# A block-attention and recurrent layer on one core: the slots of the attention loop re-ordered, and its transposes split into two row halves

## The chip, the cores and the metric

The kernel runs on one core of a Trainium2 chip. The time is device microseconds from start to end of one execution, as the median of several. Besides, one execution was recorded by the hardware profiler; all rows shown come from it. PE is TensorE (matrix products and transposes), PEld its loads of stationary operands, DVE VectorE, ACT ScalarE, POOL GpSimd, SP SyncE, which issues the DMAs here.

## The reference

The input is 8 images of 256 channels and 64 x 64 pixels. The first half of the layer is block attention, the second a gated recurrence over the 4096 pixels of an image.

```
x = x + attention(layernorm_over_channels(x)) @ w_out + b_out
    8 heads of 32; queries in blocks of 8 x 8 pixels (64 queries),
    keys and values in windows of 14 x 14 (196 keys) around each block
    logits = q * 32**-0.5 . k + relative bias by row + by column; outside the image masked
    softmax over the 196 keys, times v
t = t + recurrence(layernorm(t)):
    i, f, g, o gates of x_t and h;  c = h * c + i * g;  h = o * tanh(c)
```

Everything is fp32.

## The kernel before

The attention half works in *rows*: a row is a strip of 8 pixel lines of one image (512 pixels, 8 blocks), and there are 64. Each row has 8 *units*, numbered u: two neighbouring blocks ("duo", 2 x 64 = 128 queries) by four of the eight heads. For one unit the path is this.

1. `scores` (L535): TensorE multiplies queries by keys, eight products of 64 x 64 stationary and 196 moving columns (two instructions each), into the two banks from `S_BANK`. There is one such pair of banks for all units, so scores of u + 1 wait for the exponentials of u (`p_ready`).
2. `largest` (L940): VectorE takes the maximum of 196.
3. `weigh` (L807): ScalarE takes four exponentials with their sums.
4. `invert_sums` (L947): VectorE's reciprocal; `divide_probs` (L1157): GpSimd multiplies the probabilities by it.
5. `turn_probs` (L551): TensorE transposes the probabilities, 128 queries by 196 keys for each of four heads, in two key halves of 98: eight transposes, one key half to each of two banks from `PT_BANK`.
6. `keep_turned` (L817 on ScalarE, L953 on VectorE): each engine copies one of these banks to SBUF.
7. `weigh_values` (L560): TensorE multiplies by the values, 32 small products, into `O_BANK`; `keep_result` (L958) copies that after two units.

Around this stand the other works of a row, done for neighbouring rows: the layer norm ahead of attention (`sum1`, `mean1`, `centre1`, `square1`, `var1`, `floor1`, `invert1`, `spread1`, `scale1`) for the row three later (`far`); the projections `keys`, `values`, `queries` for the row two later (`ahead`); `relate` and `place_relative`, which make the relative bias, and `place_queries`, for the next row (`after`); `output` and `residual` for the row before (`before`); and the second layer norm (`sum2` to `scale2`) for the row two before (`past`). Their results go through the two banks `MISC_A` and `MISC_B` and the statistics bank `STAT_BANK`, and the semaphores that free those banks are waited for where the next user begins.

No planner orders this: every engine has its order written out by hand, in its own `step(n)`, as eight *slots*, one for each unit. Before the change a slot of TensorE is: scores of u, a piece of other work, the values product of the unit three earlier, mostly another piece of other work, the transposes of the unit two earlier. `all_rows` (L237) runs `step` for four rows unrolled, then 28 times a loop (`Fori`) over two rows, then four rows unrolled. Each engine's loop jumps back at the end of the second row, behind slot 7. `wait_alone` (L225) puts a wait into an instruction of its own; a plain `wait_ge` may ride on the next instruction. SyncE has one queue for all DMAs, in the order of its own `step` (L341).

Behind the rows comes the recurrence (L709 to L766 on TensorE), which starts when all rows are stored.

Of the kernel before, what the change touches and what calls it, by code (L numbers as in the profile page):

```python
# [27 lines left out]
ACT = mybir.ActivationFunctionType  # L28
# [3 lines left out]
P = 128  # L32
# [43 lines left out]
def metaformer(nc, x, wq, wk, wv, wo, b_out, rel_y, rel_x, U, V, bias, ident_d, mean_d, onehot_d, mask_d, out):  # L76
    ctx = ExitStack()
    with ctx:
# [53 lines left out]
        p_t = [carve(2, HPG, P) for _ in range(2)]  # L132
# [296 lines left out]
        def _(pe):  # L429
# [58 lines left out]
            def keys(n, m):  # L488

                if m == 0:  # L490
                    pe.wait_ge(xn_ready, count(n, 1, 1))
                    await_(pe, r_evac, count(n, HEADS, -HEADS))
                else:
                    await_(pe, t_ready, count(n, 2, -6))
                project((MISC_A, MISC_B)[m], w_k, m, lambda kt: xn[:, kt, :]).then_inc(k_ready, 1)

            def values(n, i):

                pe.wait_ge(k_evac, count(n, 2, i + 1))
# [7 lines left out]
            def queries(n, m):  # L507
                pe.wait_ge(v_evac, count(n, 2, m + 1))
                project((MISC_A, MISC_B)[m], w_q, m, lambda kt: xn[:, kt, :]).then_inc(q_ready, 1)

            def relate(n, odd, ahead=True):

                if odd == 0:
                    await_(pe, q_evac, count(n, 2, 3 if ahead else 2), 2 * ROWS)
                else:
                    pe.wait_ge(r_evac, count(n, HEADS, HEADS // 2))
                qv = q_b[n[1] % 2].rearrange("p g (o r c x) -> p g o r c x", o=2, r=BLK, c=BLK)
# [33 lines left out]
            def turn_probs(n, u):  # L551
                pe.wait_ge(pn_ready, count(n, UNITS, u + 1))
                for kh in range(2):
                    await_(pe, (pt0_evac, pt1_evac)[kh], count(n, UNITS, u))
                    for s in range(HPG):
                        last = nc.tensor.transpose(ps[0:KH, PT_BANK + kh, P * s:P * s + P],  # L556
                                                   probs[u % BUFS][:, s, KH * kh:KH * kh + KH], ident)
                    last.then_inc(pt_ready, 1)

            def weigh_values(n, u):  # L560
# [8 lines left out]
                for kh in range(2):  # L569
                    for par in range(2):  # L570
                        for j in range(HPG):
# [4 lines left out]
                                      p_t[u % 2][0:KH, kh, slot, Q * par:Q * par + Q],  # L576
# [3 lines left out]
            def output(n, m):  # L580

                if m == 0:
                    pe.wait_ge(o_evac, count(n, DUOS, DUOS))
                    await_(pe, q_evac, count(n, 2, 8), 2 * ROWS)
                else:
                    pe.wait_ge(t_ready, count(n, 2, 1))
                project(MISC_B, w_o, m, lambda kt: o_b[n[1] % 2][:, kt, :].rearrange("p (x r c) -> p r x c", x=NB, r=BLK))\
                    .then_inc(y_ready, 1)

            def step(n):  # L590
                before, past, after, ahead, far = row(n, -1), row(n, -2), row(n, 1), row(n, 2), row(n, 3)
                def weigh_late(u):
                    if u >= 3:
                        weigh_values(n, u - 3)
                    elif exists(before):
                        weigh_values(before, u + UNITS - 3)

                def turn_late(u):
                    if u >= 2:
                        turn_probs(n, u - 2)  # L600
                    elif exists(before):
                        turn_probs(before, u + UNITS - 2)

                scores(n, 0)
                if exists(far):
                    mean1(far)
                weigh_late(0)
                if exists(ahead):
                    keys(ahead, 0)
                turn_late(0)  # L610

                scores(n, 1)
                if exists(past):
                    mean2(past)
                weigh_late(1)
                if exists(ahead):
                    keys(ahead, 1)
                turn_late(1)

                scores(n, 2)  # L620
                if exists(ahead):
                    values(ahead, 0)
                weigh_late(2)
                if exists(ahead):
                    values(ahead, 1)
                turn_late(2)

                scores(n, 3)
                if exists(ahead):
                    queries(ahead, 0)  # L630
                weigh_late(3)
                if exists(ahead):
                    queries(ahead, 1)
                turn_late(3)

                scores(n, 4)
                if exists(after):
                    relate(after, 0)
                weigh_late(4)
# [4 lines left out]
                turn_late(4)  # L644

                scores(n, 5)
                if exists(far):
                    spread1(far)
                weigh_late(5)
                if exists(before):  # L650
                    output(before, 0)
                turn_late(5)

                scores(n, 6)
                if exists(after):
                    relate(after, 1)
                weigh_late(6)
                turn_late(6)

                scores(n, 7)  # L660
                if exists(past):
                    spread2(past)
                weigh_late(7)
                if exists(before):
                    output(before, 1)
                turn_late(7)
# [13 lines left out]

            pe.wait_ge(proj_consts, 16 * 5)
# [10 lines left out]
            all_rows(pe, step)  # L692
            end, past = (0, ROWS - 1), (0, ROWS - 2)
            weigh_values(end, UNITS - 3)
            turn_probs(end, UNITS - 2)
            mean2(past)
            weigh_values(end, UNITS - 2)
            turn_probs(end, UNITS - 1)
            var2(past)
            weigh_values(end, UNITS - 1)  # L700
# [646 lines left out]
```

## Time and profile before

| | |
|---|---|
| median of 3 runs | 4669.51 us (4665.8 to 4677.31) |
| profiled execution | 4672.46 us |
| its span, first to last instruction | 4670.6 us |
| mean granted TensorE clock | 0.981 of full speed |
| busy: PE, PEld, DVE, ACT, POOL | 95%, 73%, 51%, 58%, 39% |
| scores blocks (attention stage) | from 91.1 us to 2996.7 us |

Busy shares are shares of the whole span, which has two stages with different limits; a row of the stretch table or of the timeline belongs to one of them. In the timeline, a block's duration goes from the start of its first instruction to the modelled end of its last, so blocks overlap by their pipeline tails, and the time from one block's start to the next block's is what the block costs. "Idle" in brackets is time without any PE instruction in flight; what stands behind the arrow is what the profile takes to have ended it.

### The profile page before, as it was taken

The numbers are of one execution on the slowest core, as the hardware profiler recorded it, in microseconds if no ns is written. First come the engines' busy times: TensorE is split into PE (matmuls) and PEld (weight loads), VectorE is DVE, ScalarE is ACT, GpSimd is POOL, SyncE is SP. The second block draws the span as 40 slices with busy tenths as digits, with TensorE's granted clock in tenths as the row PEclk, the third lists the DMA queues.
The fourth block names the chain that finished last, engine by engine and source line by source line (L and its number), as shares of the span: only waits on it lengthen the run. The fifth ranks groups of instructions, "written<-read, shape, count | busy, mean of one in ns | idle before, by whom it ended". The sixth has DMA issues, their size and how long they took to land. (4 is left out here: it accounts for less than half of the span.)

```text
span 4670.6 us, 138361 instructions
## 1 busy us (share of the span) xinstructions
PE 4430.0 (95%) x52160; PEld 3414.7 (73%) x52160; DVE 2371.9 (51%) x4046; ACT 2697.3 (58%) x7799; POOL 1810.6 (39%) x1173
## 2 busy tenths in 40 slices
PE   5999999999999999999999999799999999999998
PEld 3666666666666666666666666589999999999997
DVE  1556565665656565656566565523333333333333
ACT  3666666666666666666666666444444444444443
POOL 2444454545455444444454544411122222222222
PEclk8999999999999999999999999999999999999999
DMA  4445444545454454544454544520120220220200
GB/s 128 116 127 123 127 125 124 126 126 130 120 130 125 126 126 126 125 124 125 125 128 124 130 119 122 132 114 0 72 94 13 108 108 0 108 108 0 108 36 36
DMA packets 737431, 486.09 MB, mean 104 GB/s; under 512 B 548858, under 2 KB 683002, under 8 KB 733308
## 3 DMA queue, kind: packets, MB, share of 16 engines
q1 hardware_dynamic: 737020, 479.59, 36.7%
q8 instruction: 383, 6.28, 0.6%
q14 instruction: 28, 0.23, 0.0%
HBM read 310.92 MB, written 168.57 MB: 103 GB/s over the span
## 5 line engine op out<-in xcount | busy, mean ns | idle before, releaser
L1159 POOL TENSOR_TENSOR arena<-arena 128x784 f32<-128x784 f32 x512 | 765.3, 1495 | 1351.5 <-DVE arena L951 1350.5
L813 ACT ACTIVATE arena<-ps,arena 128x196 f32<-128x196 f32 x2048 | 840.4, 422 | 446.4 <-DVE arena L945 446.4
L870 ACT ACTIVATE arena<-ps,gate_bias 128x128 f32<-128x128 f32 x1824 | 569.9, 363 | 849.2 <-PE ps L726 849.2
L726 PEld LDWEIGHTS ps<-arena 128*128 128x128 f32 x7296 | 862.3, 192 | 18.1 <-DVE arena L1060 1.8
L726 PE MATMUL ps<-arena 128*128 128x128 f32 x7296 | 863.8, 275 | 1.9 <-DVE arena L1060 1.6
L717 PE MATMUL ps<-arena 128*128 128x256 f32 x3648 | 839.7, 380 | 11.7 <-issue 11.7
L485 PE MATMUL ps<-arena 128*128 128x512 f32 x1536 | 773.9, 627 | 3.7 <-DVE arena L919 2.8
L717 PEld LDWEIGHTS ps<-arena 128*128 128x128 f32 x3648 | 671.4, 191 | 91.1 <-issue 12.0
L556 PEld LDWEIGHTS ps<-arena 128*98 128x98 f32 x4096 | 462.6, 129 | 183.7 <-issue 168.0
L803 ACT ACTIVATE arena<-arena 32x512 f32<-32x512 f32 x512 | 577.7, 1128 | 9.6
L1052 DVE TENSOR_TENSOR arena<-arena 128x256 f32<-128x256 f32 x304 | 129.3, 425 | 837.4 <-ACT arena L870 837.4
L945 DVE TENSOR_REDUCE arena<-ps 128x4 f32<-128x784 f32 x512 | 497.8, 972 | 104.2 <-PE ps L546 101.0
L556 PE MATMUL ps<-arena 128*98 128x128 f32 x4096 | 539.8, 275 | 0.0
L1214 POOL TENSOR_TENSOR arena<-arena 128x1024 f32<-128x1024 f32 x64 | 190.2, 2971 | 874.0 <-DVE arena L1060 874.0
L546 PE MATMUL ps<-arena 64*64 64x196 f32 x8192 | 474.2, 347 | 54.9 <-ACT arena L803 41.8
L956 DVE COPY arena<-ps 98x512 f32<-98x512 f32 x512 | 353.6, 691 | 333.3 <-PE ps L556 321.3
L820 ACT ACTIVATE arena<-ps 98x512 f32<-98x512 f32 x512 | 304.7, 595 | 261.8 <-PE ps L556 261.8
L485 PEld LDWEIGHTS ps<-arena 128*128 128x128 f32 x1536 | 265.7, 192 | 246.2 <-issue 213.9
L574 PEld LDWEIGHTS ps<-arena 98*32 98x32 f32 x16384 | 258.9, 111 | 220.8 <-issue 211.1
L936 DVE TENSOR_TENSOR arena<-ps,arena 32x512 f32<-32x512 f32 x512 | 351.9, 687 | 131.1 <-PE ps L526 119.1
L813 ACT ACTIVATION_READ_ACCUMULATOR arena<-ps,arena 128x1 f32 x2048 | 417.0, 204 | 0.0
L546 PEld LDWEIGHTS ps<-arena 64*64 64x64 f32 x8192 | 271.8, 135 | 167.2 <-issue 152.3
(58 smaller groups left out, 4303.2 us busy)
## 6 DMA issues: line engine op xcount, KB each, us to landing
arena<-v_scratch SPq DMA_DIRECT2D x1024, 98.0 KB
arena<-in_x SPq DMA_DIRECT2D x128, 512.0 KB, 4.3
arena<-k_scratch SPq DMA_DIRECT2D x256, 225.5 KB, 3.8
arena<-tn_scratch SPq DMA_DIRECT2D x9, 4096.0 KB, 21.4
k_scratch<-arena SPq DMA_DIRECT2D x64, 512.0 KB, 3.8
v_scratch<-arena SPq DMA_DIRECT2D x64, 512.0 KB, 4.5
t_scratch<-arena SPq DMA_DIRECT2D x256, 128.0 KB, 4.2
tn_scratch<-arena SPq DMA_DIRECT2D x256, 128.0 KB, 3.3
```

The lines of the kernel that those rows point to most:

```text
L485: last = mm(ps[:, bank, :], w[:, kt, m * P:(m + 1) * P], rhs(kt), start=(kt == 0), stop=(kt == G - 1))
L546: last = mm(ps[Q * par:Q * par + Q, S_BANK + hl, 256 * a:256 * a + KEYS], q_a[n[1] % 2][dims, pair, i, Q * hl:Q * hl + Q], keys_of(k_line[ ...
L556: last = nc.tensor.transpose(ps[0:KH, PT_BANK + kh, P * s:P * s + P], probs[u % BUFS][:, s, KH * kh:KH * kh + KH], ident)
L717: mm(dst[:, m], w_u[:, k, kt, P * m:P * m + P], src[:, kt], start=(m == 0 and kt == 0), stop=False, skip_group_check=True)
L726: last = mm(ps[:, 3 * (r // 2 % 2) + k, lo:lo + COLS], w_h[:, k, kt, P * m:P * m + P], prev[:, kt, :], start=False, stop=(m == G - 1 and k ...
L803: copy(dst.rearrange("p (x o) q -> p o x q", o=2), q_b[n[1] % 2][lo:lo + D, g, :].rearrange("p (o q x) -> p o x q", q=Q, o=2), ACT.Copy)\
L813: last = copy(probs[u % BUFS][:, s, :], ps[:, S_BANK + s // 2, 256 * (s % 2):256 * (s % 2) + KEYS], ACT.Exp, bias=nmx[u % BUFS][:, s:s + 1 ...
L870: last = nc.scalar.activation(gate[k][:, COLS * m:COLS * m + COLS], ps[:, 3 * (r // 2 % 2) + k, COLS * (G * (r % 2) + m):COLS * (G * (r % ...
L936: tt(to_all[to:to + D, :, a, odd::2, Q * hl:Q * hl + Q], ps[lo:lo + D, MISC_A, :].rearrange("p (g q x) -> p g x q", g=G, x=NB // 2), far.u ...
L945: nc.vector.tensor_reduce(nmx[u % BUFS], s, AX_X, ALU.max, negate=True).then_inc(mx_ready, 1)
L956: cp(p_t[u % 2][0:KH, 1].rearrange("p l q -> p (l q)"), ps[0:KH, PT_BANK + 1, :]).then_inc(pt1_evac, 1)
L1159: nc.gpsimd.tensor_tensor(probs[u % BUFS], probs[u % BUFS], rc[u % BUFS].unsqueeze(2).to_broadcast([P, HPG, KEYS]), ALU.mult)\
```

## The change

There are two parts. First, each transpose of 128 rows becomes two of 64 rows, one for each block of the duo (`par`); the two go to different row halves of the array and to different banks, and `p_t` is laid out accordingly. Each bank now holds one block's both key halves, and both are announced behind the last transposes. The waits ahead of them are instructions of their own.

Second, the order. TensorE's slot becomes: transposes of u - 2, other work, scores of u, values product of u - 2. The other work is dealt to the slots anew, and the other engines' orders with it: ScalarE copies the turned bank of u - 2 at the start of the slot; VectorE takes `largest` last in its slot and the reciprocal of the unit before in it; GpSimd divides the unit before. `sum1`, `sum2` stand in slots 6 and 2; `spread2` and `scale2` are done for the row three before (`late`) in slot 0; the two query projections stand together in slot 6. `keys` both go to `MISC_B`. TensorE's code is cut into `first_part` (slots 0 to 5 and slot 6 up to the query projections) and `last_part` (the rest), and its loop runs over last part, first part, so that it jumps back behind the query projections. The other engines' loops stay where they were.

```diff
-        p_t = [carve(2, HPG, P) for _ in range(2)]
+        p_t = [carve(2, 2, HPG, Q) for _ in range(2)]
...
             def turn_probs(n, u):
-                pe.wait_ge(pn_ready, count(n, UNITS, u + 1))
+                wait_alone(pe, pn_ready, count(n, UNITS, u + 1))
+                await_alone(pe, pt0_evac, count(n, UNITS, u))
+                await_alone(pe, pt1_evac, count(n, UNITS, u))
                 for kh in range(2):
-                    await_(pe, (pt0_evac, pt1_evac)[kh], count(n, UNITS, u))
                     for s in range(HPG):
-                        last = nc.tensor.transpose(ps[0:KH, PT_BANK + kh, P * s:P * s + P],
-                                                   probs[u % BUFS][:, s, KH * kh:KH * kh + KH], ident)
-                    last.then_inc(pt_ready, 1)
+                        for par in range(2):
+                            rows = slice(Q * par, Q * par + Q)
+                            lo = Q * (HPG * kh + s)
+                            last = nc.tensor.transpose(ps[0:KH, PT_BANK + par, lo:lo + Q],
+                                                       probs[u % BUFS][rows, s, KH * kh:KH * kh + KH], ident[rows, rows])
+                            if kh == 1 and s == HPG - 1:
+                                last.then_inc(pt_ready, 1)
...
+            def first_part(n):
+                before, past, late = row(n, -1), row(n, -2), row(n, -3)
+                after, ahead, far = row(n, 1), row(n, 2), row(n, 3)
+                turn_next(n, 0)
+                if exists(late):
+                    spread2(late)
+                if exists(after):
+                    relate(after, 0)
                 scores(n, 0)
+                weigh_next(n, 0)
+                turn_next(n, 1)
                 if exists(far):
                     mean1(far)
                 if exists(ahead):
                     keys(ahead, 0)
                 scores(n, 1)
+                weigh_next(n, 1)
+                turn_next(n, 2)
+                if exists(ahead):
+                    keys(ahead, 1)
+                    values(ahead, 0)
+                scores(n, 2)
+                weigh_next(n, 2)
+                turn_next(n, 3)
                 if exists(past):
                     mean2(past)
                 if exists(ahead):
                     values(ahead, 1)
                 scores(n, 3)
+                weigh_next(n, 3)
+                turn_next(n, 4)
+                if exists(after):
+                    relate(after, 1)
                 scores(n, 4)
+                weigh_next(n, 4)
+                turn_next(n, 5)
                 if exists(far):
                     var1(far)
                 if exists(past):
                     var2(past)
+                if exists(before):
+                    output(before, 0)
                 scores(n, 5)
+                weigh_next(n, 5)
+                turn_next(n, 6)
+                if exists(ahead):
+                    queries(ahead, 0)
+                    queries(ahead, 1)
+            def last_part(n):
+                before, far = row(n, -1), row(n, 3)
+                scores(n, 6)
+                weigh_next(n, 6)
+                turn_next(n, 7)
                 if exists(far):
                     spread1(far)
                 if exists(before):
                     output(before, 1)
+                scores(n, 7)
+                weigh_next(n, 7)
...
+                with pe.Fori(2, ROWS // 2 - 2) as half:
+                    for n in range(2):
+                        last_part((half, n))
+                        first_part((half, n + 1))
...
                 for u in range(UNITS):
-                    divide_probs(n, u)
...
+                    if u == 2 and exists(past):
+                        sum2(past)
+                    if u == 6 and exists(next_far):
+                        sum1(next_far)
+                    if u >= 1:
+                        divide_probs(n, u - 1)
```

## Rows read from the trace of the kernel before

**Rows 1.** Stretch table: from:to, length, busy us (count) of each engine, clock, DMA.

```profile
1000.00:1500.00 500.00, 476.73 (x6993) 321.62 (x6982) 301.42 (x481) 332.61 (x962) 248.12 (x176) 0.99 0.50 126
```

**Rows 2.** Timeline of TensorE: start, us, line, tile, count [idle <-releaser]; rows 52 apart.

```profile
361.61 0.89 PE L546 MATMUL ps<-arena 64*64 64x196 f32 x16 [1.76 <-ACT arena L803]
...
2754.14 0.90 PE L546 MATMUL ps<-arena 64*64 64x196 f32 x16 [1.93 <-ACT arena L803]
```

**Rows 3.** Timeline of TensorE, one row of the loop.

```profile
1008.02 0.90 PE L546 MATMUL ps<-arena 64*64 64x196 f32 x16 [1.64 <-ACT arena L803]
1008.84 1.12 PE L434 MATMUL ps<-arena 128*128 128x512 f32 x2
1009.90 0.65 PE L574 MATMUL ps<-arena 98*32 98x64 f32 x32
1010.48 1.98 PE L485 MATMUL ps<-arena 128*128 128x512 f32 x4
1012.30 1.04 PE L556 MATMUL ps<-arena 128*98 128x128 f32 x8
1013.27 0.90 PE L546 MATMUL ps<-arena 64*64 64x196 f32 x16
...
1019.34 1.99 PE L503 MATMUL ps<-arena 128*128 128x256 f32 x8
...
1025.47 1.98 PE L485 MATMUL ps<-arena 128*128 128x512 f32 x4
1027.39 0.65 PE L574 MATMUL ps<-arena 98*32 98x64 f32 x32
...
1031.59 1.15 PE L522 MATMUL ps<-arena 128*64 128x64 f32 x32
...
1033.60 0.65 PE L574 MATMUL ps<-arena 98*32 98x64 f32 x32
1034.18 1.95 PE L439 MATMUL ps<-arena 128*128 128x1 f32 x16
1035.99 1.05 PE L556 MATMUL ps<-arena 128*98 128x128 f32 x8
...
1038.61 0.62 PE L446 MATMUL ps<-arena 128*128 128x128 f32 x4 [0.74 <-POOL arena L1155]
1039.16 0.65 PE L574 MATMUL ps<-arena 98*32 98x64 f32 x32
```

**Rows 4.** Waits of TensorE over these 52 rows: us, times, longest us.

```profile
PE ps L546 <- ACT arena L803: 41.8, 26, 2.1
PE ps L434 <- POOL arena L1120: 35.3, 29, 1.3
PE ps L446 <- POOL arena L1155: 23.8, 37, 0.7
```

**Rows 5.** Line L241, the loop branch: duration ns min/median/max.

```profile
L241 PEldq COMPARE_BRANCH  x28: 83/3684/4405, 357.0 to 2842.2; - x28
```

**Rows 6.** Timeline of SyncE in the same row: loads of values.

```profile
1030.51 15.72 SPq L292 DMA_DIRECT2D arena<-v_scratch  x16
```

**Rows 7.** Timeline of TensorE, two slots in the last row.

```profile
2936.24 0.89 PE L546 MATMUL ps<-arena 64*64 64x196 f32 x16 [0.98 <-ACT arena L813]
...
2940.08 0.89 PE L546 MATMUL ps<-arena 64*64 64x196 f32 x16 [0.29 <-ACT arena L813]
```

**Rows 8.** Timeline of the other engines behind one scores block.

```profile
1014.23 0.97 DVE L945 TENSOR_REDUCE arena<-ps 128x4 f32<-128x784 f32 x1 [0.16 <-PE ps L546]
...
1015.39 0.42 ACT L813 ACTIVATE arena<-ps,arena 128x196 f32<-128x196 f32 x1 [0.65 <-DVE arena L945]
...
1017.16 0.18 DVE L951 RECIPROCAL arena<-arena 128x4 f32<-128x4 f32 x1 [1.95 <-ACT arena L813]
...
1017.41 1.50 POOL L1159 TENSOR_TENSOR arena<-arena 128x784 f32<-128x784 f32 x1 [0.42 <-DVE arena L951]
```

**Rows 9.** Group by line and form, weight loads: busy us, mean ns, idle.

```profile
L556 PEld LDWEIGHTS ps<-arena 128*98 128x98 f32 x4096 | 462.6, 129 | 183.7 <-issue 168.0 <-POOL arena L1159 1.5
```

More of the change, by code:

```diff
@@ L583, in output, with turn_next @@
                     pe.wait_ge(o_evac, count(n, DUOS, DUOS))
-                    await_(pe, q_evac, count(n, 2, 8), 2 * ROWS)
+                    await_(pe, v_evac, count(n, 2, 8), 2 * ROWS)
                 else:
                     pe.wait_ge(t_ready, count(n, 2, 1))
+                    await_(pe, q_evac, count(n, 2, 8), 2 * ROWS)
                 project(MISC_B, w_o, m, lambda kt: o_b[n[1] % 2][:, kt, :].rearrange("p (x r c) -> p r x c", x=NB, r=BLK))\
                     .then_inc(y_ready, 1)
[L590 to L602, printed above, removed]
+            def turn_next(n, u):
+                if u >= 2:
+                    turn_probs(n, u - 2)
+                elif exists(row(n, -1)):
+                    turn_probs(row(n, -1), u + UNITS - 2)
@@ L691, in _ @@
             pe.wait_ge(q_evac, 4)
-            all_rows(pe, step)
-            end, past = (0, ROWS - 1), (0, ROWS - 2)
-            weigh_values(end, UNITS - 3)
+            chain_rows()
+            end, past, late = (0, ROWS - 1), (0, ROWS - 2), (0, ROWS - 3)
             turn_probs(end, UNITS - 2)
-            mean2(past)
+            spread2(late)
             weigh_values(end, UNITS - 2)
             turn_probs(end, UNITS - 1)
+            mean2(past)
+            weigh_values(end, UNITS - 1)
+            output(end, 0)
             var2(past)
-            weigh_values(end, UNITS - 1)
+            output(end, 1)
             spread2(past)
-            for m in range(G):
-                output(end, m)
             mean2(end)
@@ L855, in _ @@
             end = (0, ROWS - 1)
-            for u in range(3):
-                keep_turned(end, UNITS - 3 + u)
+            for u in range(2):
+                keep_turned(end, UNITS - 2 + u)
             act.wait_ge(tn_stored, 64 * ROWS)
@@ L971, in step @@
             def step(n):
-                before, past, after, far = row(n, -1), row(n, -2), row(n, 1), row(n, 3)
+                before, past, late, after, far = row(n, -1), row(n, -2), row(n, -3), row(n, 1), row(n, 3)
                 for u in range(UNITS):
-                    if u >= 3:
-                        keep_turned(n, u - 3)
-                    elif exists(before):
-                        keep_turned(before, u + UNITS - 3)
-                    largest(n, u)
                     if u == 0:
@@ L1023, in _ @@
             all_rows(dve, step)
-            end, past = (0, ROWS - 1), (0, ROWS - 2)
-            keep_turned(end, UNITS - 3)
+            end, past, late = (0, ROWS - 1), (0, ROWS - 2), (0, ROWS - 3)
             residual(past, 1)
@@ L1028, in _ @@
             keep_turned(end, UNITS - 2)
+            invert_sums(end, UNITS - 1)
+            scale2(late)
+            keep_turned(end, UNITS - 1)
             centre2(past)
-            keep_turned(end, UNITS - 1)
             keep_result(end, 3)
+            residual(end, 0)
             floor2(past)
+            residual(end, 1)
             scale2(past)
-            for m in range(G):
-                residual(end, m)
             centre2(end)
@@ L1186, in step @@
                             invert2(past)
-                if exists(row(n, 4)):
-                    sum1(row(n, 4))
             for n in range(3):
```

159 lines of the change are left out of this document (82 added, 77 removed).

## The prediction

> **What bounds the kernel now.** I read the stretch table first. In 500 us of the attention stage TensorE is busy for 476.73, ScalarE 332.61, VectorE 301.42, GpSimd 248.12 [rows 1]: TensorE's queue, worked in program order, is the resource. The recurrent stage behind it is untouched. The timeline gives the length of a row: 361.61 to 2754.14 are 52 rows, 46.0 us each [rows 2]. Then I read one row block by block, from the start of a block to the start of the next, which takes in pipeline tails and first weight loads [rows 3]: scores 0.82 (1008.02 to 1008.84), values 0.58 (1009.90 to 1010.48), eight transposes 0.97 (1012.30 to 1013.27), a projection 1.82, the same for a values projection (its duration is 1.99 against 1.98), a mean 1.06, relate 2.01, both variances 1.81, a spread 0.55. A projection with a block of another shape behind it pays about 0.1 more: that is what a mean of two matmuls costs beyond two fourths of 1.82, with its load. Without any waiting, a row of before is 8 x (0.82 + 0.58 + 0.97) = 18.96 and between them 2 means, 8 projections (two of them with the 0.1), 2 relates, the variances and 2 spreads: 2.12 + 14.76 + 4.02 + 1.81 + 1.10 = 23.81. That makes 42.8. So 3.2 us a row are waits.
>
> The waits name them [rows 4]: 26 waits of 41.8 at the scores (every second row), 35.3 for GpSimd's sum L1120, 23.8 for L1155; with the 0.27 of pipeline tail that each hides (92 waits) that is 2.4 us a row. The first is put down to ScalarE L803, but the one that these scores need is the last of eight, which the code issues ahead of the previous slot's exponentials. The wait stands where TensorE's sequencer jumps back, and the branch takes 3.684 us [rows 5]. The engine stood 1.64 at 1008.02, so only some 2 us of work were queued in front of the jump.
>
> **The change, part by part.** *The branch.* It now follows turn and two query projections: 3.64 us of matmuls, plus the turn, are queued when the sequencer jumps. Against 3.68 and the few instructions behind it, nothing to 0.4 stays per pair of rows; I take 0.1 a row. The old price, 1.64 + 0.27 per pair, goes.
>
> *The sums and spreads.* GpSimd's sum1 is issued two slots before the mean that needs it, sum2 one slot earlier than its mean, and spread2 comes a whole row after its rstd. The waits of L434 and L446 should go. What is late next is the normalised probabilities, below. On SyncE's queue the four stores of the normalised row now wait for a scale in the next row's first slot, and everything of that row stands behind them. But the sixteen loads of values ahead of them fill the queue until 1046.23, 38.2 us into a row [rows 6], about a whole new row, and those loads are first needed some 11 us into the next; what follows the stores waits for the keys' copies in slot 2 anyway. I cost it at nothing; if the loads came late, the first values block would wait for them.
>
> *Transposes.* Eight of 128 rows x 98 columns against 128 identity columns become sixteen of 64 x 98 against 64, alternating between two row halves and two banks. Now one takes 0.109 on average (0.97 less about 0.1 of tail, over eight). Half the columns is 0.055. If the halves run side by side: 8 x 0.056 = 0.45, plus a tail of 0.11 and a first load, put at 0.04, = 0.60. One after the other: 16 x 0.055 + 0.15 = 1.03. That is the pair of bounds if loads stay hidden; the third end is loads that don't hide (below). The nearest row is the scores block: sixteen 64-row matmuls of 196 columns in 0.82, while at a projection's pace (512 columns in 0.43 to 0.46) they would take 2.6 one by one. Four quarter tiles, in two row halves and two banks, do run side by side there. So I take 0.60, 0.37 less per unit.
>
> *Instruction counts elsewhere* are equal: same scores, values and projections. The values' moving operand is 64 contiguous words either way. ScalarE's copy of a turned bank can no longer start at half time; it starts behind all sixteen. It lies under the misc and the scores of its slot, 2.8 us at least against 0.6 to 0.7 of a copy.
>
> *The new row.* A slot is turn 0.60, misc, scores 0.82, values 0.58 = 2.00 + misc. Misc by slot: 0: spread and relate 2.56; 1: mean and keys 0.96 + 1.82 = 2.78; 2: 1.72 + 1.92 = 3.64; 3: 2.78; 4: relate 2.01; 5: variances and output 3.63; 6: 3.64; 7: spread and output 2.31. (Two full-height blocks in a row share one first load and one tail, so 0.1 goes from the first.) Sum 23.35 + 16.0 = 39.35.
>
> *Waits in the new row.* The scores bank is single: scores(u+1) follow the exponentials of u. Two slots with little else in the last row stand 2936.24 to 2940.08, 3.84 apart [rows 7]; every new slot is 4.01 or longer, so this does not bind. The second chain does: scores at 1013.27, maximum 1014.23, exponentials from 1015.39, reciprocal 1017.16, GpSimd's division 1017.41 + 1.50 = 1018.91 [rows 8]. Probabilities are ready 5.64 after their scores; the turn now comes in the slot after next, 1.40 (0.82 + 0.58) behind the following scores. With a hand-over of 0.14 (3.84 less the 3.70 or so that the exponentials end after scores) a slot must be 4.38 long; with two more separate waits ahead of the turn, at up to the same 0.14 each, 4.66. Short of that are slots of 4.01, 4.31 and 4.56: together 0.44 to 1.10 a row. I take 0.9, with 0.2 for waits that come in between, and 0.1 for the branch: 40.6 a row.
>
> Saved: 46.0 - 40.6 = 5.4 us. There are 64 rows, the first two short and the last two with little beside the chain: 62 x 5.4 = 335. The profiled execution was 4672.46 (span 4670.6 and 1.9 around it), 3 above the median of 4669.51. 4672.5 - 335 = 4337, and the forecast is 4337.
>
> **Rivals.**
> (a) The halves do not overlap: turn 1.03, row 39.35 + 8 x 0.43 = 42.8, the slots are then all over 4.4 and 0.4 of waits stay: 43.2. 62 x 2.8 = 174: 4498. For it: no row shows a transpose in half height. Against it: the scores.
> (b) Waits in the new order: the copies of a turned unit stand behind the exponentials of the unit before on ScalarE, which end about 3.7 after their scores; the copy ends near 4.5, and in the shortest slot the values are due at 4.83. If each slot loses 0.35 more, 2.8 a row: 43.4, 4511. For it: ScalarE has 332 of 500 now, near 8 tenths in a row of 40. Against: only the shortest slots are that near. Were 0.65 lost in every slot, the gain would be gone.
> (c) Slower: weight loads don't hide inside their own half. A load of 98 columns lasts 129 ns [rows 9]; if each half must finish a transpose, load, and go on, a unit is 8 x (0.129 + 0.055) + 0.11 = 1.58, even with the halves side by side. Row 39.35 + 8 x 0.98 = 47.2, +1.2: 4747. It decides from a turn of 1.43 upwards, where 39.35 + 8 x 0.83 reaches 46.0. Against it: eight full-height loads of the same 98 columns now hide at 0.109 per transpose. The Trainium skill, TensorE: Matmul & The Clock Gate (Part 3, The mechanism), states that loads overlap running matmuls only where the row group differs, which would give (c); the transposes of before, all in one row group, disagree at 0.109 each. The same page (LDWEIGHTS) states that a load takes its columns over 1.2 GHz, whatever its rows: 82 ns for 98 columns, an estimate by which (c) would be a turn of 1.2 and a row of 44.2.
> (d) The branch stays exposed although it is moved: 1.9 per pair, 0.95 a row less 0.1: 4390, inside the main case's own range.
>
> **Chances.** Forecast, with (d): 0.62, its own range 4290 to 4420. (a) 0.12. (b) 0.14, of which 0.04 eats the whole gain. (c) 0.09, and 0.03 for a slower result by other waits. About 0.3%, 14 us, is what a measurement tells from no change. Faster: 0.62 + 0.12 + 0.10 = 0.84; the same 0.04; slower 0.12. The range takes in (a) and (b): 4280 to 4560, with the slower cases and the loss of the whole gain, together under 0.2, left out.
>
> **What would show it.** Transposes: sixteen records per unit in pairs that start together, 0.60 from the turn's start to the next block; near 1.0 is (a), near 1.6 is (c). Branch: no idle at the scores behind the query projections, where a branch still lasts 3.7. Sums and spreads: the waits of L434 and L446 gone from TensorE's list. Row length 40.6, with the idle that is left in front of the transposes in slots 0 and 5 (released by GpSimd's division). If instead the values block waits for the copies, (b) holds. The forecast is wrong if a row is over 42.

## The result and the profile after

The changed kernel takes 4535.02 us (4 runs, 4526.51 to 4537.46) against 4670.8 before: the ratio is 0.9705, with an interval of 0.9688 to 0.9723. That is 136 us faster where 333 were forecast. The profiled execution took 4534.3.

The page of the changed kernel, its span, part 1 and the clock line of part 2:

```profile
span 4532.4 us, 147854 instructions
...
PE 4275.7 (94%) x56256; PEld 3281.0 (72%) x56256; DVE 2366.3 (52%) x4046; ACT 2666.0 (59%) x7799; POOL 1808.4 (40%) x1173
...
PEclk8999999999999999999999999799999999999999
```

The clock line differs from before by a 7 in the middle, where the rows end; a slice of 113 us is too coarse to show what matters here. The stretch table shows it. Columns are as in [rows 1]; the third number from the end is the granted clock. First after, with a stretch of 6 us inside a row ahead of the whole middle of the attention stage:

```profile
1069.20:1075.20 6.00, 5.99 (x40) 3.79 (x40) 3.17 (x7) 3.34 (x10) 3.88 (x4) 0.72 0.10 29
...
300.00:2650.00 2350.00, 2219.38 (x37944) 1472.28 (x37940) 1477.13 (x2355) 1603.35 (x4709) 1213.64 (x858) 0.96 0.52 132
```

and the same middle of before:

```profile
300.00:2650.00 2350.00, 2241.64 (x32895) 1513.18 (x32887) 1416.07 (x2251) 1557.16 (x4497) 1157.23 (x818) 0.98 0.50 125
```

TensorE ran at 0.96 of full speed in the changed rows, 0.98 before. The 0.72 of the short stretch is a time at 2.4 GHz and a time at 1.2 GHz, the lower of its two levels.

The timeline of TensorE after. L555 is the scores, L588 the values, L569 the transposes, L446 a spread, L485 a projection, L439 the variances. The row from 1043.05 to 1090 has the loop's jump in it, ahead of the scores at 1082.85:

```profile
1043.05 0.89 PE L555 MATMUL ps<-arena 64*64 64x196 f32 x16
1043.87 0.65 PE L588 MATMUL ps<-arena 98*32 98x64 f32 x32
1044.83 0.66 PE L569 MATMUL ps<-arena 64*98 64x64 f32 x16 [0.30 <-issue]
1045.41 0.65 PE L446 MATMUL ps<-arena 128*128 128x128 f32 x4
...
1053.60 0.65 PE L588 MATMUL ps<-arena 98*32 98x64 f32 x32
1054.18 0.65 PE L569 MATMUL ps<-arena 64*98 64x64 f32 x16
1054.77 1.98 PE L485 MATMUL ps<-arena 128*128 128x512 f32 x4
...
1069.80 2.23 PE L439 MATMUL ps<-arena 128*128 128x1 f32 x16
1071.89 3.36 PE L485 MATMUL ps<-arena 128*128 128x512 f32 x4
1075.18 0.90 PE L555 MATMUL ps<-arena 64*64 64x196 f32 x16
1076.00 0.65 PE L588 MATMUL ps<-arena 98*32 98x64 f32 x32
1076.59 0.65 PE L569 MATMUL ps<-arena 64*98 64x64 f32 x16
1077.17 3.70 PE L485 MATMUL ps<-arena 128*128 128x512 f32 x8
1082.85 0.89 PE L555 MATMUL ps<-arena 64*64 64x196 f32 x16 [1.98 <-issue]
1083.67 0.52 PE L588 MATMUL ps<-arena 98*32 98x64 f32 x19
1086.74 0.65 PE L588 MATMUL ps<-arena 98*32 98x64 f32 x13 [2.55 <-issue]
1087.32 1.09 PE L569 MATMUL ps<-arena 64*98 64x64 f32 x16
```

Three things are to be seen. A turn of sixteen halves costs 0.58 to 0.59 (1044.83 to 1045.41, 1054.18 to 1054.77). A projection costs 1.82 elsewhere, but 3.29 behind the variances (1071.89 to 1075.18). And at the jump TensorE stands twice: 1.98 at the scores, and 2.55 more in the middle of the values, after 19 of 32 products. The answer to [rows 5], and to [rows 4] for 300 to 2650 us:

```profile
L704 PEldq COMPARE_BRANCH  x28: 83/3532/4332, 374.1 to 2743.8; - x28
```

```profile
PE ps L588 <- issue: 49.8, 26, 3.0
PE ps L555 <- issue: 40.4, 48, 2.1
PE ps L569 <- POOL arena L1203: 27.2, 48, 0.6
```

The waits for GpSimd's sums and rstd that [rows 4] showed are not among the waits of this stretch any more. The branch costs the sequencer as much as before, 3.532 us against 3.684, and now ends in two idle times, which nothing in the profile released ("issue"). What is left at the transposes is a wait for the probabilities.

From the second scores of one row to the second scores of the next, once the loop runs, rows without the jump take 40.4 to 42.4 us (40.4 to 40.6 in most), rows with it 44.9 to 49.6; the mean over rows 5 to 58 is 43.93, against 46.04 before, and 40.6 was forecast.

### The profile page after: what moved, and what is told of

Its sections match the earlier page's. It is cut to its first block, busy times and chain, and to the rows that moved or that the text cites. A ratio compares the mean times of both kernels' runs of the same rounds, so it can differ in the third digit from the quotient of the medians.

```text
span 4532.4 us, 147854 instructions
## 1 busy us (share of the span) xinstructions
PE 4275.7 (94%) x56256; PEld 3281.0 (72%) x56256; DVE 2366.3 (52%) x4046; ACT 2666.0 (59%) x7799; POOL 1808.4 (40%) x1173
## 4 chain that ended last, share of the span: by engine, by line
PE 69%; issue 14%; POOL 13%; ACT 2%; DVE 1%; POOLq 0%; ACTq 0%; DVEq 0%
PE ps L758 18%; PE ps L749 17%; PE ps L485 12%; PE ps L555 5%; POOL arena L1203 5%; PE ps L569 4%; PE ps L588 4%; POOL arena L1186 2%; PE ps L506 2%; PE ps L439 2%; ACT arena L845 2%; POOL arena L1189 1%; PE ps L446 1%; PE ps L434 1%; PE ps L531 1%
## 5 line engine op out<-in xcount | busy, mean ns | idle before, releaser
L758 PEld LDWEIGHTS ps<-arena 128*128 128x128 f32 x7296 | 862.3, 192 | 18.1 <-DVE arena L1104 1.8
L485 PE MATMUL ps<-arena 128*128 128x512 f32 x1536 | 795.5, 650 | 6.3 <-DVE arena L955 2.8
L749 PEld LDWEIGHTS ps<-arena 128*128 128x128 f32 x3648 | 671.5, 191 | 91.1 <-issue 11.9
L555 PE MATMUL ps<-arena 64*64 64x196 f32 x8192 | 469.2, 344 | 56.0 <-issue 42.1
L555 PEld LDWEIGHTS ps<-arena 64*64 64x64 f32 x8192 | 271.6, 135 | 335.6 <-issue 315.1
L485 PEld LDWEIGHTS ps<-arena 128*128 128x128 f32 x1536 | 293.6, 205 | 286.8 <-issue 268.5
L588 PEld LDWEIGHTS ps<-arena 98*32 98x32 f32 x16384 | 260.5, 111 | 210.7 <-issue 208.9
L588 PE MATMUL ps<-arena 98*32 98x64 f32 x16384 | 349.5, 224 | 55.2 <-issue 53.6
L569 PE MATMUL ps<-arena 64*98 64x64 f32 x8192 | 346.4, 226 | 51.7 <-POOL arena L1203 40.3
L569 PEld LDWEIGHTS ps<-arena 64*98 64x98 f32 x8192 | 275.7, 127 | 105.6 <-issue 71.7
```

Source lines behind the costliest of these rows:

```text
L485: last = mm(ps[:, bank, :], w[:, kt, m * P:(m + 1) * P], rhs(kt), start=(kt == 0), stop=(kt == G - 1))
L555: last = mm(ps[Q * par:Q * par + Q, S_BANK + hl, 256 * a:256 * a + KEYS], q_a[n[1] % 2][dims, pair, i, Q * hl:Q * hl + Q], keys_of(k_line[ ...
L569: last = nc.tensor.transpose(ps[0:KH, PT_BANK + par, lo:lo + Q], probs[u % BUFS][rows, s, KH * kh:KH * kh + KH], ident[rows, rows])
L588: last = mm(ps[D * j:D * j + D, O_BANK, lo:lo + Q], v_t[n[1] % 2][0:KH, 2 * duo + par, kh, D * h:D * h + D], p_t[u % 2][0:KH, par, kh, slo ...
L749: mm(dst[:, m], w_u[:, k, kt, P * m:P * m + P], src[:, kt], start=(m == 0 and kt == 0), stop=False, skip_group_check=True)
L758: last = mm(ps[:, 3 * (r // 2 % 2) + k, lo:lo + COLS], w_h[:, k, kt, P * m:P * m + P], prev[:, kt, :], start=False, stop=(m == G - 1 and k ...
```

## The experiments

The theory from here: **J**, the gain is lost where TensorE jumps back, in two stalls, and **C**, part of it where TensorE's clock falls to 1.2 GHz. The rival **O** was that the new order holds the waits itself. Each kernel was timed in three rounds beside before. "Row" is the mean of rows 5 to 58 as above, "clock" the granted clock of 300 to 2650 us from the stretch table. The kernels were run in three sets, in which before took 4672.4, 4667.0 and 4668.5; across sets, differences of medians agree with those of the ratios to some 10 us.

| kernel | us | ratio to before (95%) | row | clock |
|---|---|---|---|---|
| before | 4667 to 4672 | 1 | 46.04 | 0.98 |
| after | 4535.0 | 0.9705 (0.9688 to 0.9723) | 43.93 | 0.96 |
| e1_straight | 4418.3 | 0.947 (0.9443 to 0.9497) | 41.80 | 0.97 |
| e2_pad80 | 4466.6 | 0.9562 (0.9545 to 0.9579) | 42.37 | 0.98 |
| e3_order | 4491.7 | 0.9614 (0.9598 to 0.963) | 42.92 | 0.99 |
| e4_halves | 4748.7 | 1.0182 (1.0135 to 1.023) | 46.72 | 0.95 |
| e7_pad80_residual | 4417.1 | 0.9471 (0.9454 to 0.9489) | 41.61 | 0.98 |
| e8_straight_output_first | 4376.7 | 0.9375 (0.9359 to 0.939) | 40.92 | 0.99 |
| e10_straight_full | 4446.1 | 0.9531 (0.9511 to 0.9551) | 42.03 | 1.00 |
| e11_straight_busy | 4356.1 | 0.9321 (0.9295 to 0.9346) | 40.87 | 1.00 |
| e12_loop_all | 4360.4 | 0.9345 (0.9329 to 0.936) | 40.82 | 1.00 |
| e13_straight_full_busy | 4425.0 | 0.9482 (0.9466 to 0.9498) | 41.84 | 1.00 |
| e14_pad60 | 4582.5 | 0.9828 (0.9804 to 0.9851) | 44.44 | 0.96 |
| e15_halves_straight | 4582.4 | 0.9829 (0.9803 to 0.9854) | 44.37 | 0.96 |

### No jump at all: e1_straight

```diff
-                first_part((0, 4))
-                with pe.Fori(2, ROWS // 2 - 2) as half:
...
+                for n in range(ROWS):
+                    first_part((0, n))
+                    last_part((0, n))
```

> After, but TensorE's rows are written out one behind the other, with no loop and no jump. Theory J (the gain is lost where TensorE jumps back: the sequencer is late at the jump, and a second fetch stands behind the first, and the clock falls behind these stalls): all rows become like the rows without a jump, 40.4 to 42.1 us; with a mean of 41.2 against 43.9 over some 56 rows that is 150 us: 4385. Theory O (the new order itself carries the waits, and the jump only shows them): 4500 to 4535. A third, code that comes too slowly even in a straight line: 4535 or slower.

Measured 4418.3, 117 us faster than after. The rows with 45 to 49 us are gone, so O falls and J holds for the larger part. But rows of 42 to 44 are left between those of 40.4, which J alone doesn't explain; 33 us of the 150 expected did not come. The timeline of e1_straight shows where, in two of its rows:

```profile
1073.11 0.65 PE L569 MATMUL ps<-arena 64*98 64x64 f32 x16 [0.81 <-POOL arena L1194]
1073.69 2.57 PE L439 MATMUL ps<-arena 128*128 128x1 f32 x16
1076.12 3.76 PE L485 MATMUL ps<-arena 128*128 128x512 f32 x4
1079.81 1.59 PE L555 MATMUL ps<-arena 64*64 64x196 f32 x16
...
1160.48 1.95 PE L439 MATMUL ps<-arena 128*128 128x1 f32 x16
1162.29 1.96 PE L485 MATMUL ps<-arena 128*128 128x512 f32 x4
1164.18 0.89 PE L555 MATMUL ps<-arena 64*64 64x196 f32 x16
```

In the second row, variances, projection and the way to the scores cost 1.81 and 1.89, in the first 2.43 and 3.69, with the scores slow behind them: 1.59 against 0.90 elsewhere. Ahead of the slow blocks stand a wait for probabilities, 0.81, and a turn of halves; ahead of the fast ones there is no such wait. The granted clock's records have 143 us at the lower level between 300 and 2650 us in this kernel, all of it starting in the variances or in the projection behind them; in before there are 85, in after 198. The wait alone does not settle it: in e1_straight the clock fell in 26 of the 44 rows with a wait of over 0.15 us ahead of that turn, and in 3 of the 12 others.

### The second stall: e2_pad80 and e14_pad60

```diff
+            for _ in range(80):
+                pe.sem_inc(passed, 1)
             pe.wait_ge(proj_consts, 16 * 5)
```

(60 instead of 80 in e14_pad60.)

> After, with 80 semaphore increments more at the very start of TensorE's program, where it waits for its first data; they only move all later code by 80 instructions. Theory J with fetches in fixed blocks of code (the jump's target now lies so near the end of a block that some 75 instructions later the next block is missing): the second stall, 1.45 to 3.0 us in the values block, goes in every jump: 27 times about 2.2 is 60: 4475. If the stall in the values block is a wait for data: unchanged, 4535.

> After with 60 increments at the start instead of 80. If code comes in fixed blocks of 16 KB (256 instructions of 64 bytes) and 75 or so were left behind the jump's target without increments, 60 leave some 15: the next block is then missing in the first 15 instructions, within the scores block, and the stall in the values block goes there, no shorter: 4520 to 4540. If any shift heals it, for another reason: 4467.

With 80, 4466.6. Nothing in the loop is different except where its code lies, and the wait at the values (L588, 49.8 us in after) isn't in the list any more; the wait at the scores is as it was:

```profile
PE ps L555 <- issue: 41.6, 30, 2.5
PE ps L569 <- POOL arena L1205: 30.7, 55, 0.7
```

With 60, 4582.5: worse than without any. The timeline of e14_pad60 at a jump:

```profile
1081.64 3.70 PE L485 MATMUL ps<-arena 128*128 128x512 f32 x8
1087.35 0.56 PE L555 MATMUL ps<-arena 64*64 64x196 f32 x6 [2.01 <-issue]
1091.16 1.46 PE L555 MATMUL ps<-arena 64*64 64x196 f32 x10 [3.25 <-issue]
1092.55 0.76 PE L588 MATMUL ps<-arena 98*32 98x64 f32 x20
```

The second stall has moved forward, from the nineteenth values product to the sixth scores product, some 60 instructions earlier, and isn't shorter. So it is tied to a place in the code and not to a wait for data: shift the code by 60 and it comes some 60 instructions sooner, by 80 and it is gone. The Trainium skill, Runtime: NRT & Kernel Launch (Instruction fetch mechanics), states that code is fetched in blocks of 16 KiB, 256 instructions, and that a taken branch whose target isn't held breaks the sequential prefetch. The runs agree: the trace's own queue of code moves in packets of 16384 bytes, and the counts of 60 and 80 fit a block that ends some 75 instructions behind the jump's target. With 80, the end of that block lies ahead of the target instead. That queue on the pages of after and of e2_pad80 (packets, MB, share):

```profile
q8 instruction: 443, 7.26, 0.7%
q8 instruction: 416, 6.82, 0.6%
```

27 packets fewer are moved, about one for each of the 28 jumps. The times of the packets in the trace of after tie both stalls to them: in each of the 26 jumps between 300 and 2650 us one packet falls into the branch, which ends 1.4 to 1.6 us behind the packet's landing, and the next one lands 1.2 to 1.6 us ahead of the end of the stall in the values.

That 60 cost 48 us more than none (57 by the ratios) was not expected. The stall begins earlier and is longer (3.25 against 2.55 in the jumps shown), but it ends as before, 1.3 to 1.6 us behind the packet. Over 26 jumps the idle time of both stalls is 111 us against 87; the clock at 0.96 stays as low as in after.

### The first stall: e7_pad80_residual

The wait that holds the sequencer is seen on VectorE in after. The columns are those of the timeline:

```profile
1076.14 0.97 DVE L981 TENSOR_REDUCE arena<-ps 128x4 f32<-128x784 f32 x1 [2.30 <-PE ps L555]
1077.03 0.41 DVE L997 COPY arena<-ps 128x256 f32<-128x256 f32 x1
1077.48 0.75 DVE L1005 SCALAR_TENSOR_TENSOR arena<-ps,bo,arena 128x512 f32<-128x512 f32 x1
```

L1005 is the residual of the first output half; it ends at 1078.23. The second query projection waits for it, since both use one bank, and the jump's record in the trace starts at 1078.38. By then TensorE was 1.2 us into the 3.6 us of the two projections (1077.17). So 2.4 us were queued, not 3.64 and a turn.

```diff
+                        if exists(before):
+                            residual(before, 0)
                     if u == 7 and exists(far):
...
-                    if u == 6 and exists(before):
-                        residual(before, 0)
```

> After with the 80 increments at the start, and VectorE's residual of the first output half moved one slot earlier, behind the last relative bias of slot 5 and ahead of that slot's maximum. The second query projection waits for this residual, and TensorE's sequencer reached the jump 0.1 us after it, with only 2.4 us of products queued. If that wait makes the sequencer late, the jump's own stall (1.0 to 2.1 us, with 0.27 behind it) goes or falls under 0.5: 27 times 1.3 is 35 less than with the increments alone: 4430. If the sequencer is late for another reason (room in TensorE's queue): unchanged at 4467.

Measured 4417.1: 50 us less than e2_pad80 by the medians and 42 by the ratios, where 37 were expected. Waits of e7_pad80_residual, 300 to 2650 us:

```profile
PE ps L569 <- POOL arena L1205: 31.7, 57, 0.7
...
PE ps L555 <- issue: 7.0, 18, 0.9
```

The scores' idle fell from 41.6 to 7.0. Some 1.3 a jump are that. From the jump's start TensorE now works on for 3.8 to 3.9 us before it stands, where in after it was 2.4 to 2.7. The clock may have a part too: in after, of the 47 stretches at 1.2 GHz about half begin in or behind a jump's stalls, and in this kernel all 19 begin in the variances or the projection behind them.

### The clock: e8_straight_output_first, e11_straight_busy, e12_loop_all

```diff
+                if exists(before):
+                    output(before, 0)
                 if exists(far):
                     var1(far)
                 if exists(past):
                     var2(past)
-                if exists(before):
-                    output(before, 0)
```

> Rows written out without a jump, and in slot 5 the output projection ahead of the two variances instead of behind them. In the straight rows 143 us of half clock are left, all of it in or behind the variances, which follow a wait for probabilities and the transposes. Theory C (the clock falls because wait, transposes and single-column products follow each other): with the projection between, fewer such stretches; if all go, 143 / 2 = 70 us: 4350. If the variances alone bring the clock down: unchanged, 4418, the projection behind it no longer slowed but the scores instead.

Measured 4376.7, 42 us faster than e1_straight, 60% of the most that was expected; eight rows of 42 remain. The time at the lower level fell from 143 to 34 us, and eight of its nine stretches now begin three blocks behind the variances, in the turn after the next scores and values.

e11_straight_busy leaves the order and gives the array something to do. The variance's products take 64 columns of the same constant where one was enough:

```diff
-                    last = mm(ps[:, STAT_BANK, col + t:col + t + 1], src[:, P * t:P * t + P], mean_w[:, 0:1], start=(t == 0),
+                    lo = Q * (col + t)
+                    last = mm(ps[:, STAT_BANK, lo:lo + Q], src[:, P * t:P * t + P], mean_w[:, 0:Q], start=(t == 0),
...
-                ts(vs1, ps[:, STAT_BANK, 0:TILES], EPS_C, None, ALU.add).then_inc(floored1, 1)
+                ts(vs1, ps[:, STAT_BANK, 0:Q * TILES:Q], EPS_C, None, ALU.add).then_inc(floored1, 1)
```

> No jump, halves, and the variances' products take 64 moving columns, all of the same weights, instead of one; the first column of each is read as before. Each of these products is bound by its weight load, so the block should stay near 1.8 us. Theory C, that the clock falls for want of work in the array: the half clock behind the variances goes, 4350 to 4380. If it is not the columns: 4418.

Measured 4356.1. The stretch table of e11_straight_busy gives 1.00 for the clock, and its timeline shows what the wider products cost (L440, the variances):

```profile
300.00:2650.00 2350.00, 2282.17 (x40737) 1530.79 (x40733) 1586.64 (x2529) 1719.25 (x5065) 1293.96 (x915) 1.00 0.57 141
```

```profile
1052.54 2.00 PE L440 MATMUL ps<-arena 128*128 128x64 f32 x16
1054.37 1.94 PE L486 MATMUL ps<-arena 128*128 128x512 f32 x4
```

From the variances to the projection, 1.83 against 1.81 in e1_straight and in [rows 3]. So 64 times the columns cost 0.02 us a row, and 62 us came back. The waits at the transposes are the same as in e1_straight, 23.4 and 16.9 us there, 21.3 and 18.2 here. The time at the lower level fell from 143 to 17 us, and none of it begins in the variances. That shows the part of C that was changed, the columns: with single-column products in this place the clock fell in 29 of 56 rows, with wide ones in none here and in one of e12_loop_all below. What the wait and the short turn ahead of them add was not tried by itself.

This kernel shows too that code written out in a line is not free of waits for code: of its 68 us of idle time, some 20 are single stalls ahead of other blocks than the transposes that nothing in the profile released, up to 2.0 long, and they end 1.3 to 1.6 us behind the landing of a packet of code.

> The loop kept: after with the 80 increments, the residual one slot earlier, and the variances with 64 moving columns. Theory J with C: both stalls at the jump and the half clock behind the variances go together; a row of 40.6 to 40.9, 4417 less 40 to 50: 4365 to 4380, level with the straight kernel with busy variances (4356). If jump and clock are one loss counted twice: 4400 to 4417.

e12_loop_all puts 80 increments, the earlier residual and the busy variances together, with the loop kept. Measured 4360.4, 5 us under the 4365 to 4380 that were expected and far from the 4400 of its rival. So jump and clock are not one loss counted twice; e11_straight_busy (4356.1) and this repaired loop are level, and both are faster than before and after.

### The two parts of the change by themselves: e3_order, e4_halves, e10, e13, e15

e3_order takes the halves out, e4_halves takes the order out:

```diff
-                        for par in range(2):
-                            rows = slice(Q * par, Q * par + Q)
...
+                        last = nc.tensor.transpose(ps[0:KH, PT_BANK + kh, P * s:P * s + P],
+                                                   probs[u % BUFS][:, s, KH * kh:KH * kh + KH], ident)
+                    last.then_inc(pt_ready, 1)
```

> The new order and the moved loop alone; the transposes are full height again, eight of 128 rows, one key half to a bank. If the halves are worth what their records say (0.59 against 0.97 a unit), less the waits for probabilities that a longer turn hides (0.5 a row): 62 times 2.5 is 155 slower than after: about 4690, no gain over before at all. If the turn lies beside other limits: under 4600.

> The transposes in halves alone, in the order and the loop of before. Theory J: the path is TensorE's queue, and all 0.38 a unit come off: 8 x 0.38 x 62 = 188: 4485, faster than after. If the waits of before (for GpSimd's sums, at the jump) take it back: 4600 to 4670.

The first expectation of each missed, and to opposite sides: 4690 and 4485. For e3_order the other one came, under 4600; for e4_halves neither did. The order alone gives 4491.7, faster than the whole change; the halves alone 4748.7, slower than before by 1.8%, though its four runs spread from 4715 to 4776. In e3_order the timeline shows full-height turns (L566):

```profile
1029.79 1.06 PE L566 MATMUL ps<-arena 128*98 128x128 f32 x8
1030.68 0.60 PE L446 MATMUL ps<-arena 128*128 128x128 f32 x4
...
1045.51 1.08 PE L566 MATMUL ps<-arena 128*98 128x128 f32 x8
1046.43 1.02 PE L434 MATMUL ps<-arena 128*128 128x512 f32 x2
```

0.89 to 0.92 where a full-height block follows, and not the 0.97 that [rows 3] have ahead of scores. Also, with sixteen instructions fewer in a unit (eight transposes and their loads) the jump's target lies elsewhere in the code: no wait at the values is in this kernel's list, and its clock is 0.99. In the changed kernel the halves pay for those two. The second stall is an accident of where the code lies: against e2_pad80, which has no second stall either, e3_order is 25 us slower. The waits of e4_halves and of its straight version, 300 to 2650 us; first e4_halves:

```profile
PE ps L546 <- issue: 98.0, 25, 4.4
...
PE ps L579 <- DVE arena L961: 28.6, 51, 0.6
```

98.0 us at the scores behind the jump, 3.9 in each of 25, where before had 1.6. The turn is the last block ahead of the jump in this order, and it now has waits of its own; the jump's record at 1004.08 stands 0.1 behind the start of a turn at 1003.97, so no more than the rest of that turn, 0.5 us, was queued. Which of the waits held it was not tried. Besides, the values wait for the copies (L579 by DVE), and the clock is at 0.95.

> The transposes in halves in the order of before, with no jump. Halves alone made the loop slower, 4749, with 107 us of wait at the scores behind the jump. Theory J: without the jump they gain: rows of 44 to 44.4 against 46.0, 4545 to 4590. If it is the order of before that turns halves into waits (for the copies and GpSimd's sums) and half clock: 4640 or more.

e15_halves_straight is e4_halves with no loop on TensorE: 4582.4, as J expected, 166 us under e4_halves. Its own waits are those of before's order, GpSimd's sum most of all:

```profile
PE ps L434 <- POOL arena L1126: 90.9, 53, 1.8
PE ps L579 <- issue: 21.3, 52, 0.6
```

What the halves are worth in the new order without a jump was asked twice, with the single-column variances (e10_straight_full against e1_straight) and with the wide ones (e13_straight_full_busy against e11_straight_busy):

> New order, no jump, transposes of full height (eight of 128 rows). It prices the halves without any jump. Theory C: the rows stay at the 41.8 that stood between jumps with full height, with hardly any half clock: 62 rows as in the straight kernel, 4418 plus or minus 10, so that the halves give nothing net. If the halves keep 0.30 a unit: 8 x 0.30 x 62 = 149 slower, 4567.

> New order, no jump, busy variances, transposes of full height. It prices the halves where the clock does not fall. With full height hardly any half clock was left (20 us), so the busy variances bring 0 to 10: 4436 to 4446, against 4356 with halves: then the halves are worth 80 to 90, three times the 28 that they gave without the busy variances. If the busy variances speed full height as much as halves (90 to 60): 4380, and the halves are worth 28 at most.

4446.1 - 4418.3 = 28 us; 4425.0 - 4356.1 = 69. The first was not expected to be above 10, the second was to be 80 to 90: the wide variances bring full height 21 us as well: its clock rounded to 1.00 already, but a few rows of 43 to 44 are gone. In this order the halves save 0.32 a unit, 2.5 us a row, but 1.0 of row length is what arrives with a whole clock, and 0.2 where it falls. Much of the rest became idle time of TensorE. The stretch of e13_straight_full_busy, against that of e11_straight_busy above:

```profile
300.00:2650.00 2350.00, 2341.07 (x36204) 1633.13 (x36206) 1561.91 (x2475) 1685.56 (x4948) 1267.45 (x897) 1.00 0.54 138
```

TensorE stands 9 us with full height and 68 with halves, some 1.0 a row more: what the turn gives, the waits for the probabilities and for code take in part.

## Why the prediction was wrong

**The branch: the step that failed.** "3.64 us of matmuls, plus the turn, are queued when the sequencer jumps" took every wait of these blocks as long done. One was not: the second query projection waits for a residual that VectorE does behind the scores' maximum, and until it came the sequencer stood ahead of the jump. Nothing was taken for a second fetch. Where 0.1 us a row was put, 26 jumps (300 to 2650 us) cost 49.8 at the values and most of 40.4 at the scores; counted from block start to block start, that is 3.9 us per pair of rows, 2 a row. The runs price it by taking it away: 68 us for the second stall (e2_pad80), 50 for the first (e7_pad80_residual), each with the clock that fell behind it. Rival (d), the branch stays exposed, had the first stall at 53 us, near the 50 that it was worth, but was given no chance of its own; the second stall, 68, stood in no rival. The prediction's own sign came: rows were to be under 42 and take 43.9. That 4535 lies in the whole range, 4280 to 4560, is luck: its upper part stood there for (a) and (b), at 4498 and 4511, and neither happened.

**The clock: a term that was missing.** [Rows 1] said 0.99, and the sum took the higher level throughout. Before had falls behind the variances too, 85 us between 300 and 2650, which the sum left in its waits. It had filled part of the 3.2 us of waits a row with 0.27 of tail hidden by each. [Rows 3] have 0.07: transposes last 1.04, and the next block starts 0.97 behind their start. By that, the 92 waits of [rows 4] are 2.1 a row and not 2.4. 85 us at half rate lose up to 42 in 51 rows, 0.8 a row by this estimate, and that is most of what the waits leave of the 3.2. What a shorter turn and a wait ahead of the variances do to these falls was not asked. e12_loop_all against e7_pad80_residual prices it at 57 us; the time at the lower level in the attention stage went from 138 to 34 us, an estimate of up to 52.

198 us lie between forecast and result: 68 + 50 + 57 = 175 of them are these, and 23 are left between e12_loop_all and 4337, of which no run shows the cause.

**The transposes: right as a block, mis-sized as a saving.** 0.60 was forecast and 0.58 measured: a half starts a transpose every 0.056 us, with the other half's between, so the halves run side by side, with their loads hidden, and (a) and (c) fall. The Trainium skill's rule in TensorE: Matmul & The Clock Gate (Part 3, The mechanism), that loads overlap running products only where row groups differ, is not what this shows: one half's eight loads of 98 columns would need 1.58 for the unit with each waiting for its own half. But the saving of 0.37 set 0.60 against the 0.97 of the old order; in the new order a full-height turn would have cost 0.89 to 0.92.

**The sums, spreads and SyncE: right.** The waits for GpSimd's sums and rstd went. SyncE's loads of values in after, answering [rows 6], in the row whose first scores are at 1005.93:

```profile
1029.23 16.07 SPq L292 DMA_DIRECT2D arena<-v_scratch  x16
```

They start 23 us into the row and end 39 in, where 38 and about a whole new row were forecast, and no values block waited for them between 300 and 2650 us; the cost of nothing held here. It held narrowly: in e11_straight_busy, whose rows have about the forecast length, six values blocks did wait for these loads, 3.7 us in all.

**The new row: right where no jump and no fall of the clock is in it.** Such a row takes 40.4, of 40.6 forecast. The wait that is left stands where it was put, at the transposes of slots 0 and 5: 27.2 for the probabilities and 8.2 that nothing in the profile released ("issue"), in 53.5 rows, are 0.66 a row, with 0.07 of tail for each of the 75 waits about 0.8, against 0.9 forecast. Rival (b) falls: between 300 and 2650 us no values block waited for its copy, in after or, with the clock up, in e11_straight_busy and e12_loop_all.

## What to carry to other kernels

Here a jump cost the engine that runs closest to its limit up to twice: the fetch at the jump, which work already queued must cover, and the next block of code, which depended on where the target lay. To see how much is queued, look for the last wait of the sequencer ahead of the jump, not for the work in front of it; and before a loop is judged, try the same code straight or moved by some instructions. A saving in a TensorE block is worth its time only if the clock stays up: after a change that thins out the work, read the granted clock around the blocks that stream few columns.

## What the runs showed of the hardware that was not expected

- 80 or 60 instructions that only count up a semaphore, at a place where TensorE waits anyway, moved the whole time to 4466.6 or 4582.5 us, from 4535.0.
- The granted clock fell to 1.2 GHz in blocks whose products stream one column, though TensorE shows no idle time there: 5.99 of 6.00 us busy, at 0.72. With 64 columns in nearly the same time (1.83 against 1.81) it stayed at 2.4 there.
- The branch and the second stall each ended 1.2 to 1.6 us after a packet of 16384 bytes of code had landed, in each of 26 jumps.
- Sixteen fp32 transposes of 64 x 98, in two row halves, take 0.58 us from their start to the next block's, eight of 128 x 98 0.97, or 0.89 to 0.92 ahead of a full-height block.
